# Expert loops of ScalarE and VectorE: two forms of the last block for three, fewer waits, an aligned loop head

## The chip, the cores and the metric

One core of one Trainium2 chip runs one program for the whole layer. The metric is device time in microseconds, from the program's start to its end, and the median of several runs counts. The engines are TensorE (PE, with its weight loads as PEld), VectorE (DVE), ScalarE (ACT), GpSimd (POOL) and SyncE (SP). Each has its own instruction stream, and they meet at semaphores.

## What is computed

1354 tokens of width 256 go through graph attention, and then through a mixture of experts: one shared expert for every token, and 16 routed ones of which each token takes four.

```python
def _swiglu(x, w1, w2, w3):
    a = x @ w1
    return a * jax.nn.sigmoid(a) * (x @ w2) @ w3
gate_out = x @ gate_w + routing_bias
top_v, top_i = jax.lax.top_k(gate_out, K)          # K = 4 of E = 16
chosen = jax.nn.one_hot(top_i, E, dtype=x.dtype).sum(axis=-2)
probs = jax.nn.softmax(jnp.where(chosen > 0, gate_out, NEG), axis=-1)
out = _swiglu(x, sw1, sw2, sw3)
for e in range(E):
    out = out + _swiglu(x, w1[e], w2[e], w3[e]) * (probs * chosen)[..., e:e + 1]
```

The hidden width is 1365. All matrices are float32; the kernel splits each operand into a high and a low part in a shorter format and adds up three products.

## The kernel before

**Tiles and blocks.** The tokens lie in 11 tiles of 128. The shared expert comes first, in four blocks of 3, 3, 3 and 2 tiles. The rows of each routed expert are then gathered, in an order found at run time, and worked off in blocks: as many blocks of two tiles as are needed, then one last block that has two tiles, three tiles, or three of which the last is at most half full. That last sort is called narrow (320 columns in place of 384). In this run there are 22 routed blocks for 16 experts, and most experts in the second half have one block only.

**One block** (`compute`, on each engine) goes through 11 chunks of the hidden width. For chunk c TensorE makes the two up products (12 matmuls, L1241), ScalarE takes silu of the first (L662), VectorE multiplies by the second (L1032, `h_done`), ScalarE rounds the result to its high part (`hh`, L648), VectorE subtracts to get the low part (`hl`, L1022), and two chunks later TensorE makes the down products (L1252, L1256). TensorE may start the up products of chunk c only when `h_done` of chunk c-2 is there: it can be two chunks ahead of VectorE and no more. At the block's end VectorE scales the result by the routing weight (`ysb`, L1067), and POOL adds it to the sums in HBM with an indirect DMA per tile (L504). A block's first VectorE work is a copy of the rows' weights (`meta`, L1016).

**Weights.** In an expert's last block the other engines prepare the next expert's weights, piece by piece: ScalarE the high parts (L587), VectorE and POOL the low ones (L870, L451), SP loads the piece after.

**Control.** How many blocks an expert has is only known at run time. So each engine runs a loop over the experts with branches in it. On VectorE (ScalarE's is built alike): the head of the loop tests for blocks of two tiles (L1086) and runs an inner loop over them (L1087); then it tests which form the last block has (L1092, L1093) and jumps to one of three copies of the block's code, narrow, wide or two tiles; each copy ends in a jump to the end of the loop's body (L1100), which counts and branches back to the head. In the built program VectorE's body has 324 instructions, in this order: head at 0, inner loop from 4 to 63, the test of the form at 65, narrow from 68, wide from 153, two tiles from 238, the end at 322. ScalarE's has 369, and its three copies have 97 each. The last expert stands behind the loop in a copy of its own. TensorE has a loop of its own over the same digits.

Of the kernel before, what the change touches and what calls it, by code (L numbers as in the profile page):

```python
# [9 lines left out]
ALU = mybir.AluOpType  # L10
# [2 lines left out]

P = 128
EPS = 1e-5
ATTN_EPS = 1e-5
TOPK = 4

# [10 lines left out]
def graph_attention_and_routed_experts(nc, x, adjT, w_sa, w_saT, w_gcn, a_cols, attn_cols,  # L29
# [3 lines left out]
    NTOK, D = out.shape  # L33
    NT = x.shape[0] // P
# [4 lines left out]
    NEXP = NE + 1  # L39
    CHUNKS = hidden_chunks(hidden)  # L40
    NC = len(CHUNKS)
# [18 lines left out]
    WIDE = 3  # L60
# [3 lines left out]
    NARROW = BLOCK - P // 2  # L64
# [6 lines left out]
    MAX_ROUTED = TOPK * NTOK // P + 2 * NE  # L71
# [15 lines left out]
    with ExitStack() as ctx:  # L87
# [111 lines left out]
        ysb = esb("ysb", [P, WIDE, D])  # L199
        meta = esb("meta", [P, WIDE, PW - D])  # L200
        dest = esb("dest", [P, WIDE], U32)
        wcol = esb("wcol", [P, WIDE])
        experts.close()

        ps = [ctx.enter_context(nc.psum_tensor(f"bank{i}", [P, 512], F32)) for i in range(8)]
        A_BANK, B_BANK, Y_BANK, X_BANK = (0, 2), (1, 3), (4, 5, 6), 7
# [30 lines left out]
        hh_ready, hl_ready, down_done = sem("hh_ready"), sem("hl_ready"), sem("down_done")  # L237
# [71 lines left out]
        HIGH_AT = {j + FREED: j for j in HIGH_ACT if j + FREED < NC - 1}  # L309
# [31 lines left out]
        def final_kind(eng, regs):  # L341
            return eng.snap(regs[1], min_val=0, max_val=2)
# [70 lines left out]
        def _(pool):  # L413
# [74 lines left out]
            block_no, tile_no = pool.alloc_register("pool_block"), pool.alloc_register("pool_tile")  # L488
# [46 lines left out]
                take_digit(pool, regs)  # L535

            regs = load_words(pool, "pool")
            with pool.Fori(1, NEXP - 1) as e:
                expert(e, e + 1)
            expert(NEXP - 1, None)  # L540

# [1 line left out]
        def _(act):  # L543
# [61 lines left out]
            for n in range(NT):  # L605
# [12 lines left out]
                if n in GROUP_ENDS:  # L618
                    q = GROUP_ENDS.index(n)
# [13 lines left out]
                act.dma_start(sums[first_row:first_row + size * P, :].rearrange("(q p) d -> p q d", p=P),  # L633
                              ysb[:, 0:size, :]).then_inc(y_stored, 16)

            def compute(g, t, size, nxt, first=False, rows_next=True, regs=None, n=None):

                n = n or size * P

                def high(c):  # L640

                    act.wait_ge(h_done, g * NC + (c + 1))
                    if c >= 2:
                        act.wait_ge(down_done, g * NC + (c - 1))
                    elif not first:
                        act.wait_ge(down_done, g * NC)
                    r = CHUNKS[c]
                    act.activation(hh[0:r, c % 2, 0:n], hid[0:r, c % 2, 0:n], ACT.Copy).then_inc(hh_ready, 1)  # L648

                for c in range(NC):  # L650
                    if c == 2 and isinstance(g, int) and g:
                        store_own(g - 1)
                    if c:
                        high(c - 1)

                    act.wait_ge(gate_done, g * NC + (c + 1))
                    if c >= 2:
                        act.wait_ge(hl_ready, g * NC + (c - 1))
                    elif not first:
                        act.wait_ge(hl_ready, g * NC)  # L660
                    r = CHUNKS[c]
                    act.activation(hid[0:r, c % 2, 0:n], ps[A_BANK[c % 2]][0:r, 0:n], ACT.Silu).then_inc(silu_done, 1)  # L662
                    if c == 1 and rows_next:

                        act.wait_ge(xT_psum, g * 2 + 2)
                        if not isinstance(g, int):
                            act.wait_ge(meta_read, g + (1 - NSH))
                        load_rows(t + size)
                    if c == 3 and regs is not None:
                        take_digit(act, regs)  # L670
                    elif c == 3 and isinstance(g, int) and g == NSH - 2:
                        act.wait_ge(counts_ready, 1)
                        regs_read.append(load_words(act, "act"))
                    if nxt is not None and c in HIGH_AT:
                        act.wait_ge(down_done, g * NC + (HIGH_AT[c] + 1))
                        split_high(nxt, HIGH_AT[c])
                    take_x = TAKE_X_FIRST if first else TAKE_X
                    if first and c == 4:

                        act.wait_ge(gshift, 1)  # L680
                        act.activation(top[:, :, 0:TOPK], top[:, :, 0:TOPK], ACT.Exp).then_inc(gexp_ready, 1)
                    if c == take_x[0]:

                        act.wait_ge(xT_ready, g * KD + KD)
                        take_xT(g + 1, 0)
                    if c == take_x[1]:
                        take_xT(g + 1, 1)

                act.wait_ge(up_done, g * NC + NC)
                act.wait_ge(xTf_ready, g * 2 + 4)  # L690
                high_xT(0)
                high(NC - 1)
                for k in range(1, KD):
                    high_xT(k)
                if nxt is not None:
                    for j in HIGH_ACT:
                        if j not in HIGH_AT.values():
                            act.wait_ge(down_done, g * NC + (j + 1))
                            split_high(nxt, j)

            regs_read = []
            for g, size in enumerate(SHARED):
                if g == NSH - 1:
# [3 lines left out]
                        rows_next=g == NSH - 1)  # L707
            store_own(NSH - 1)
            regs, = regs_read
            block_no, tile_no = act.alloc_register("act_block"), act.alloc_register("act_tile")  # L710
            act.reg_mov(block_no, NSH)
            act.reg_mov(tile_no, NT)

            def routed(size, nxt, regs=None, n=None):
                compute(act.snap(block_no, min_val=NSH, max_val=NSH + MAX_ROUTED // 2),
                        act.snap(tile_no, min_val=NT, max_val=NT + MAX_ROUTED - size), size, nxt, regs=regs, n=n)
                act.reg_add(block_no, block_no, 1)
                act.reg_add(tile_no, tile_no, size)

            def expert(nxt):  # L720
                more = blocks_more(act, regs)
                with act.If(more > 0):
                    with act.Fori(0, more):
                        routed(2, None)
                with act.Else():
                    pass
                kind_now = final_kind(act, regs)
                with act.If(kind_now != 1):
                    with act.If(kind_now > 1):
                        routed(WIDE, nxt, regs, NARROW)  # L730
                    with act.Else():
                        routed(WIDE, nxt, regs)
                with act.Else():
                    routed(2, nxt, regs)

            with act.Fori(1, NEXP - 1) as e:
                expert(e + 1)
            expert(None)

        @block.vector  # L740
        def _(dve):
# [266 lines left out]

            ROUTING = {0: norm_late, 1: take_late, 2: choose, 4: count_tiles, 5: count_blocks, 6: find_slots, 7: weigh}

            def compute(g, t, size, e, nxt, regs=None, n=None):

                n = n or size * P
                if e is not None:

                    dve.tensor_copy(meta[:, :, :], xg[:, :, D:PW]).then_inc(meta_read, 1)  # L1016
# [39 lines left out]
                if e is None:  # L1056

                    dve.wait_ge(y_stored, g * 16 + 16)
                    for q in range(size):
                        dve.tensor_tensor(ysb[:, q, :], ps[Y_BANK[q]][:, 0:D], xres[:, t + q, :], ALU.add)\  # L1060
                            .then_inc(y_taken, 1)
                else:

                    dve.wait_ge(meta_ready, g + (1 - NSH))
                    for q in range(size):
                        m = min(P, n - q * P)
                        dve.tensor_scalar(ysb[0:m, q, :], ps[Y_BANK[q]][0:m, 0:D], wcol[0:m, q:q + 1], None, ALU.mult)\  # L1067
                            .then_inc(y_taken, 1)

            regs_read = []  # L1070
# [2 lines left out]
            regs, = regs_read  # L1073
# [1 line left out]
            dve.reg_mov(block_no, NSH)  # L1075
            dve.reg_mov(tile_no, NT)

            def routed(size, e, nxt, regs=None, n=None):
                compute(dve.snap(block_no, min_val=NSH, max_val=NSH + MAX_ROUTED // 2),
                        dve.snap(tile_no, min_val=NT, max_val=NT + MAX_ROUTED - size), size, e, nxt, regs=regs, n=n)  # L1080
                dve.reg_add(block_no, block_no, 1)
                dve.reg_add(tile_no, tile_no, size)

            def expert(e, nxt):
                more = blocks_more(dve, regs)
                with dve.If(more > 0):  # L1086
                    with dve.Fori(0, more):  # L1087
                        routed(2, e, None)
                with dve.Else():
                    pass  # L1090
                kind_now = final_kind(dve, regs)
                with dve.If(kind_now != 1):  # L1092
                    with dve.If(kind_now > 1):  # L1093
                        routed(WIDE, e, nxt, regs, NARROW)
                    with dve.Else():
                        routed(WIDE, e, nxt, regs)
                with dve.Else():
                    routed(2, e, nxt, regs)

            with dve.Fori(1, NEXP - 1) as e:  # L1100
                expert(e, e + 1)
            expert(NEXP - 1, None)

        @block.tensor
# [345 lines left out]
```

## Time and profile before

| | us |
|---|---|
| median of 3 runs | 1029.27 |
| lowest, highest | 1026.43, 1030.04 |
| the profiled execution | 1036.1 |
| its span, first to last instruction | 1034.3 |
| TensorE busy in it | 917.2 |
| VectorE, ScalarE, POOL busy | 561.3, 461.9, 290.3 |

The profile comes from one execution, so sums of its durations are made against 1036.1. An idle stretch of an engine is put down to what ended it. "issue" means that the engine waited for nothing that the profile shows. Branches and register instructions belong to an engine's sequencer, are marked q behind its name, and don't count as busy. The routed blocks run from about 300 us to the end.

### The profile page before, as it was taken

What the parts mean: (1) busy time and instruction counts of PE and PEld (TensorE: products, weight loads), DVE (VectorE), ACT (ScalarE), POOL (GpSimd) and SP (SyncE); (2) the same over time, 40 slices, a digit from 0 to 9 for tenths busy, and PEclk for the clock granted to TensorE, in tenths of its full rate; (3) what the DMA queues carried; (4) which work ended last, traced back from release to release, by engine and by line L of the source; (5) the groups of instructions that cost most, each with busy time, mean ns of one, the idle gap of its engine ahead of it and who ended that gap; (6) DMA issues with size and microseconds to landing.
All of it is one profiled execution on the core that took longest, in us unless ns stands there. A gap on an engine that the chain in (4) does not pass through costs nothing. (4 is left out here: it accounts for less than half of the span.)

```text
span 1034.3 us, 19923 instructions
## 1 busy us (share of the span) xinstructions
PE 917.2 (89%) x6356; PEld 888.3 (86%) x6356; DVE 561.3 (54%) x1197; ACT 461.9 (45%) x927; POOL 290.3 (28%) x238
## 2 busy tenths in 40 slices
PE   4999998999999899959997799999589959899893
PEld 4888888999999899959996799999579959899893
DVE  5376688834474544536554565655256435545562
ACT  2564233433454533526453453635256435444541
POOL 4000220277031131152205413230531451342351
PEclk9999998999999999989998889999898988889997
DMA  9971214033161431355235643534455554554312
GB/s 348 286 188 53 70 45 164 34 124 104 33 182 38 123 77 26 90 136 143 63 90 124 165 139 83 135 84 103 123 145 145 143 133 130 143 136 125 72 28 69
DMA packets 63042, 120.06 MB, mean 116 GB/s; under 512 B 7072, under 2 KB 36136, under 8 KB 62832
## 3 DMA queue, kind: packets, MB, share of 16 engines
q1 hardware_dynamic: 42224, 94.75, 31.2%
q0 software_dynamic: 9968, 12.61, 7.2%
q10 hardware_dynamic: 10672, 11.09, 3.7%
q14 instruction: 160, 1.31, 0.5%
q8 instruction: 18, 0.29, 0.1%
HBM read 93.49 MB, written 26.32 MB: 116 GB/s over the span
## 5 line engine op out<-in xcount | busy, mean ns | idle before, releaser
L1241 PE MATMUL bank<-xTh,w_high 128*128 128x256 f32 (+4 forms) x1144 | 269.1, 318 | 83.6 <-DVE hid L1032 52.5
L451 POOL TENSOR_TENSOR w_low<-stage,w_high 128x768 fp32r<-128x768 f32 x72 | 126.0, 1759 | 516.1 <-DVE xTl L864 389.9
L1241 PEld LDWEIGHTS bank<-xTh,w_high 128*128 128x128 f32 (+1 forms) x1144 | 190.0, 197 | 90.8 <-DVE hid L1032 54.5
L1241 PE MATMUL bank<-xTh,w_low 128*128 128x256 f32 (+4 forms) x1144 | 259.8, 310 | 0.0
L1241 PE MATMUL bank<-xTl,w_high 128*128 128x256 f32 (+4 forms) x1144 | 257.5, 308 | 0.5 <-DVE xTl L864 0.5
L1022 DVE TENSOR_TENSOR hl<-hid,hh 128x256 fp32r<-128x256 f32 (+5 forms) x286 | 156.9, 548 | 172.4 <-ACT hh L648 172.2
L648 ACT ACTIVATE hh<-hid 128x256 fp32r<-128x256 f32 (+5 forms) x286 | 128.4, 449 | 244.9 <-PE bank L1256 131.6
L1241 PEld LDWEIGHTS bank<-xTh,w_low 128*128 128x128 f32 (+1 forms) x1144 | 195.0, 197 | 0.5
L1241 PEld LDWEIGHTS bank<-xTl,w_high 128*128 128x128 f32 (+1 forms) x1144 | 193.3, 196 | 1.3 <-DVE xTl L864 0.9
L1032 DVE TENSOR_TENSOR hid<-hid,bank 128x256 f32<-128x256 f32 (+5 forms) x286 | 131.6, 460 | 115.8 <-PE bank L1241 112.9
L662 ACT ACTIVATE hid<-bank 128x256 f32<-128x256 f32 (+5 forms) x286 | 118.3, 414 | 141.2 <-PE bank L1241 91.9
L1252 PE MATMUL bank<-w_low,hh 128*128 128x256 f32 (+1 forms) x682 | 178.8, 287 | 0.0
L1252 PE MATMUL bank<-w_high,hh 128*128 128x256 f32 (+1 forms) x682 | 176.5, 283 | 0.0
L1252 PEld LDWEIGHTS bank<-w_low,hh 128*128 128x128 f32 (+1 forms) x682 | 128.1, 188 | 1.1
L1256 PE MATMUL bank<-w_high,hl 128*128 128x256 f32 (+1 forms) x682 | 128.2, 283 | 0.5 <-DVE hl L1022 0.5
L587 ACT ACTIVATE w_high<-stage 128x768 fp32r<-128x768 f32 x149 | 123.2, 837 | 11.7 <-issue 11.7
L1252 PEld LDWEIGHTS bank<-w_high,hh 128*128 128x128 f32 (+1 forms) x682 | 127.9, 188 | 0.0
L504 POOL DMA_INDIRECT token_sums<-ysb,dest x51 | 80.1, 1571 | 158.4 <-DVE ysb L1067 106.3
L870 DVE TENSOR_TENSOR w_low<-stage,w_high 128x768 fp32r<-128x768 f32 x115 | 113.8, 990 | 0.1
L1256 PEld LDWEIGHTS bank<-w_high,hl 128*128 128x128 f32 (+1 forms) x682 | 99.7, 188 | 0.7 <-DVE hl L1022 0.7
L1016 DVE COPY meta<-xg 128x51 f32<-128x51 f32 x22 | 4.4, 202 | 107.5 <-issue 107.5
L479 POOL DMA_INDIRECT expert_inputs<-xn,slot_i x44 | 45.7, 1039 | 48.2 <-DVE xn L1006 35.1
(160 smaller groups left out, 706.2 us busy)
## 6 DMA issues: line engine op xcount, KB each, us to landing
stage<-in_w_ffn SPq DMA_DIRECT2D x170, 384.0 KB, 3.2
expert_inputs<-fill SPq DMA_DIRECT2D x19, 546.0 KB, 13.2
xg<-expert_inputs ACTq DMA_DIRECT2D x23, 409.5 KB, 4.2
adj_sb<-in_adjT SPq DMA_DIRECT2D x1, 7744.0 KB, 24.0
stage<-in_w_ffn SPq DMA_DIRECT2D x17, 304.0 KB, 2.9
out<-token_sums SPq DMA_DIRECT2D x1, 1354.0 KB, 6.0
token_sums<-ysb ACTq DMA_DIRECT2D x3, 384.0 KB, 3.2
token_sums<-ysb,dest POOLq DMA_INDIRECT x51, 4.1
```

The source lines that it names most:

```text
L451: pool.tensor_tensor(piece(WL, j), raw(e, j), piece(WH, j).bitcast(F32), ALU.subtract).then_inc(low_pool, 1)
L479: pool.indirect_dma_start(out=xs[:, :], out_offset=bass.IndirectOffsetOnAxis(ap=slot_i[0:r, k, n:n + 1], axis=0), in_=xn[0:r, n, :], in_of ...
L504: pool.indirect_dma_start(out=sums[:, :], out_offset=bass.IndirectOffsetOnAxis(ap=dest[:, q:q + 1], axis=0), in_=ysb[:, q, :], in_offset=N ...
L587: act.activation(piece(WH, j), raw(e, j), ACT.Copy).then_inc(high_act, 1)
L648: act.activation(hh[0:r, c % 2, 0:n], hid[0:r, c % 2, 0:n], ACT.Copy).then_inc(hh_ready, 1)
L662: act.activation(hid[0:r, c % 2, 0:n], ps[A_BANK[c % 2]][0:r, 0:n], ACT.Silu).then_inc(silu_done, 1)
L870: dve.tensor_tensor(piece(WL, j), raw(e, j), piece(WH, j).bitcast(F32), ALU.subtract)\
L1022: dve.tensor_tensor(hl[0:r, c % 2, 0:n], hid[0:r, c % 2, 0:n], hh[0:r, c % 2, 0:n].bitcast(F32), ALU.subtract).then_inc(hl_ready, 1)
L1032: dve.tensor_tensor(hid[0:r, c % 2, 0:n], hid[0:r, c % 2, 0:n], ps[B_BANK[c % 2]][0:r, 0:n], ALU.mult)\
L1241: last = pe.matmul(ps[bank[c % 2]][0:r, 0:n], w[:, o:o + r], x[:, k, 0:n], start=(s == 0), stop=(s == len(terms) - 1))
L1252: pe.matmul(ps[y][0:b - a, 0:D], hh[0:r, c % 2, a:b], w[0:r, o:o + D], start=(c == 0 and s == 0), stop=False)
L1256: last = pe.matmul(ps[y][0:b - a, 0:D], hl[0:r, c % 2, a:b], WH[0:r, o:o + D], start=False, stop=(c == NC - 1))
```

## The change

Of ScalarE's and VectorE's code three things change; TensorE's and SP's stay as they were, and TensorE still knows three forms of the last block.

- The narrow form goes. A narrow block now runs the wide form's code on these two engines, on 384 columns where it was 320.
- ScalarE loses two waits that an earlier wait of the same engine already covers: for `hl_ready` at every chunk from the second, and for `down_done` ahead of the rounding of a weight piece.
- The loop over the experts is placed by the loader so that its first instruction is at a multiple of 256 instructions, on POOL too, and so is the copy of the last expert behind it on ScalarE and VectorE. What lies between is jumped over.

VectorE's body then has 238 instructions (head 0, inner loop from 4, test at 65, wide from 67, two tiles from 152, end at 236), ScalarE's 229.

```diff
+FETCH_BLOCK = 256
...
-            with pool.Fori(1, NEXP - 1) as e:
+            with nc.Fori(1, NEXP - 1, engines=[pool.engine], head_slot={pool.engine: 0}) as e:
...
                     act.wait_ge(gate_done, g * NC + (c + 1))
-                    if c >= 2:
-                        act.wait_ge(hl_ready, g * NC + (c - 1))
-                    elif not first:
+                    if c == 0 and not first:
                         act.wait_ge(hl_ready, g * NC)
...
                     if nxt is not None and c in HIGH_AT:
-                        act.wait_ge(down_done, g * NC + (HIGH_AT[c] + 1))
                         split_high(nxt, HIGH_AT[c])
...
-                kind_now = final_kind(act, regs)
-                with act.If(kind_now != 1):
-                    with act.If(kind_now > 1):
-                        routed(WIDE, nxt, regs, NARROW)
-                    with act.Else():
-                        routed(WIDE, nxt, regs)
+                with act.If(final_kind(act, regs) != 1):
+                    routed(WIDE, nxt, regs)
                 with act.Else():
                     routed(2, nxt, regs)
 
-            with act.Fori(1, NEXP - 1) as e:
+            with nc.Fori(1, NEXP - 1, engines=[act.engine], head_slot={act.engine: 0}) as e:
                 expert(e + 1)
+            act.addr_align(FETCH_BLOCK, max_nops=0)
             expert(None)
...
-                        m = min(P, n - q * P)
-                        dve.tensor_scalar(ysb[0:m, q, :], ps[Y_BANK[q]][0:m, 0:D], wcol[0:m, q:q + 1], None, ALU.mult)\
+                        dve.tensor_scalar(ysb[:, q, :], ps[Y_BANK[q]][:, 0:D], wcol[:, q:q + 1], None, ALU.mult)\
...
-            with dve.Fori(1, NEXP - 1) as e:
+            with nc.Fori(1, NEXP - 1, engines=[dve.engine], head_slot={dve.engine: 0}) as e:
                 expert(e, e + 1)
+            dve.addr_align(FETCH_BLOCK, max_nops=0)
             expert(NEXP - 1, None)
```

VectorE before, the end of the inner loop and the test of the last block's form, with the start of the narrow copy behind it:

```order
L1067 TENSOR_SCALAR ysb<-bank,wcol 128x256 x2
L1081 ISA
L1087 COMPARE_AND_BRANCH
L1086 UNCONDITIONAL_BRANCH
L1092 COMPARE_AND_BRANCH
L1093 COMPARE_AND_BRANCH
L1079 ISA
L1016 COPY meta<-xg 128x51
L1030 ISA
L1032 TENSOR_TENSOR hid<-hid,bank 128x320
```

The same place of VectorE after:

```order
L1061 TENSOR_SCALAR ysb<-bank,wcol 128x256 x2
L1075 ISA
L1081 COMPARE_AND_BRANCH
L1080 UNCONDITIONAL_BRANCH
L1085 COMPARE_AND_BRANCH
L1073 ISA
L1011 COPY meta<-xg 128x51
L1025 ISA
L1027 TENSOR_TENSOR hid<-hid,bank 128x384
```

One of the two tests is gone, and what stands behind it is the wide copy, on 384 columns.

ScalarE before, from the end of the last copy (two tiles) over the end of the loop's body to the copy of the last expert:

```order
L717 ISA
L733 UNCONDITIONAL_BRANCH
L736 REGISTER_ALU
L736 COMPARE_AND_BRANCH
L722 COMPARE_AND_BRANCH
L723 UNCONDITIONAL_BRANCH
```

The same place of ScalarE after:

```order
L715 ISA
L727 UNCONDITIONAL_BRANCH
L730 REGISTER_ALU
L730 COMPARE_AND_BRANCH
L732 ISA
L720 COMPARE_AND_BRANCH
L721 UNCONDITIONAL_BRANCH
```

The new row L732 is the alignment: the loader puts what follows it at the next multiple of 256 instructions.

## Rows read from the trace of the kernel before

**Rows 1.** The page's busy time by engine, share of the span, instructions:
```profile
PE 917.2 (89%) x6356; PEld 888.3 (86%) x6356; DVE 561.3 (54%) x1197; ACT 461.9 (45%) x927; POOL 290.3 (28%) x238
```

**Rows 2.** Waits of the whole span: waiting group, releaser: us in total, times, longest.
```profile
DVE meta L1016 <- issue: 107.5, 15, 12.1
...
PE bank L1241 <- DVE hid L1032: 52.5, 9, 10.1
PE bank L1241 <- issue: 30.1, 22, 5.2
```

**Rows 3.** VectorE's sequencer, 445 to 460 us, by line: duration ns, first and last start.
```profile
L1093 DVEq COMPARE_BRANCH  x1: 47/47/47, 445.5 to 445.5; - x1
...
L1100 DVEq COMPARE_BRANCH  x1: 63/63/63, 448.8 to 448.8; - x1
L1100 DVEq FUSED_REGOPS  x1: 47/47/47, 452.9 to 452.9; - x1
...
L1086 DVEq COMPARE_BRANCH  x1: 74/74/74, 453.0 to 453.0; - x1
...
L1092 DVEq COMPARE_BRANCH  x1: 56/56/56, 455.5 to 455.5; - x1
...
L1079 DVEq FUSED_REGOPS  x1: 40/40/40, 458.6 to 458.6; - x1
```

**Rows 4.** The page's DMA queues for instructions: packets, MB, share of 16 engines.
```profile
q14 instruction: 160, 1.31, 0.5%
q8 instruction: 18, 0.29, 0.1%
```

**Rows 5.** Windows, one undisturbed block each: us, busy time (count) by engine, PEclk, DMA.
```profile
388.53:413.32 24.79, 24.41 (x204) 24.16 (x205) 11.51 (x31) 10.19 (x26) 3.11 (x2) 1.00 0.16 27
644.14:670.24 26.10, 24.41 (x204) 24.14 (x205) 18.10 (x39) 16.61 (x35) 4.16 (x3) 1.00 0.51 132
695.84:729.29 33.45, 32.03 (x238) 31.78 (x238) 20.10 (x40) 18.08 (x35) 4.37 (x3) 1.00 0.41 104
511.30:548.41 37.11, 35.81 (x238) 35.38 (x238) 21.43 (x39) 19.48 (x35) 4.44 (x3) 1.00 0.37 93
```

**Rows 6.** Windows, blocks behind a late VectorE, in four classes, with their sums:
```profile
446.25:484.88 38.63, 26.91 (x204) 26.45 (x205) 17.48 (x38) 16.73 (x35) 13.40 (x10) 0.87 0.53 133
...
sum 116.46, PE 81.43 PEld 80.04 DVE 52.08 ACT 50.32 POOL 40.25; mean PE 27.14 PEld 26.68 DVE 17.36 ACT 16.77 POOL 13.42
...
583.54:618.11 34.57, 28.45 (x204) 27.99 (x205) 18.14 (x36) 16.73 (x35) 11.78 (x9) 0.85 0.54 145
...
sum 139.37, PE 112.41 PEld 110.55 DVE 73.42 ACT 66.62 POOL 49.18; mean PE 28.10 PEld 27.64 DVE 18.35 ACT 16.65 POOL 12.29
...
802.75:838.16 35.41, 33.64 (x237) 33.12 (x238) 19.24 (x37) 18.10 (x35) 11.17 (x9) 0.96 0.51 140
912.20:952.19 39.99, 38.62 (x238) 38.19 (x238) 21.66 (x37) 19.43 (x35) 11.47 (x9) 0.92 0.45 125
952.19:993.35 41.16, 37.58 (x238) 36.83 (x238) 20.65 (x36) 19.49 (x35) 13.08 (x10) 0.96 0.24 58
...
670.24:695.84 25.60, 24.75 (x205) 24.27 (x205) 13.28 (x28) 9.86 (x26) 10.71 (x8) 1.00 0.33 87
sum 78.05, PE 76.56 PEld 75.55 DVE 40.61 ACT 30.25 POOL 31.96; mean PE 25.52 PEld 25.18 DVE 13.54 ACT 10.08 POOL 10.65
```

**Rows 7.** Groups by form, VectorE's multiply: count | busy, mean ns | idle before.
```profile
L1032 DVE TENSOR_TENSOR hid<-hid,bank 128x384 f32<-128x384 f32 x60 | 33.1, 552 | 36.7 <-PE bank L1241 36.7
...
L1032 DVE TENSOR_TENSOR hid<-hid,bank 128x320 f32<-128x320 f32 x40 | 19.5, 487 | 22.2 <-PE bank L1241 22.2
```

**Rows 8.** Scatters: issue to landing (page), a third tile's issue and VectorE's reading (timeline).
```profile
token_sums<-ysb,dest POOLq DMA_INDIRECT x51, 4.1
...
459.36 1.57 POOL L504 DMA_INDIRECT token_sums<-ysb,dest  x1 [0.82 <-DMA token_sums<-ysb,dest]
...
660.96 0.16 DVE L1049 CAST dest<-meta 128x3 uint32<-128x3 f32 x1
```

More of the change, by code:

```diff
@@ L634, in store_own, with compute @@
                               ysb[:, 0:size, :]).then_inc(y_stored, 16)
-            def compute(g, t, size, nxt, first=False, rows_next=True, regs=None, n=None):
-                n = n or size * P
+            def compute(g, t, size, nxt, first=False, rows_next=True, regs=None):
+                n = size * P
                 def high(c):
@@ L712, in _, with routed @@
             act.reg_mov(tile_no, NT)
-            def routed(size, nxt, regs=None, n=None):
+            def routed(size, nxt, regs=None):
                 compute(act.snap(block_no, min_val=NSH, max_val=NSH + MAX_ROUTED // 2),
-                        act.snap(tile_no, min_val=NT, max_val=NT + MAX_ROUTED - size), size, nxt, regs=regs, n=n)
+                        act.snap(tile_no, min_val=NT, max_val=NT + MAX_ROUTED - size), size, nxt, regs=regs)
                 act.reg_add(block_no, block_no, 1)
@@ L1009, in _, with compute @@
             ROUTING = {0: norm_late, 1: take_late, 2: choose, 4: count_tiles, 5: count_blocks, 6: find_slots, 7: weigh}
-            def compute(g, t, size, e, nxt, regs=None, n=None):
-                n = n or size * P
+            def compute(g, t, size, e, nxt, regs=None):
+                n = size * P
                 if e is not None:
@@ L1076, in _, with routed @@
             dve.reg_mov(tile_no, NT)
-            def routed(size, e, nxt, regs=None, n=None):
+            def routed(size, e, nxt, regs=None):
                 compute(dve.snap(block_no, min_val=NSH, max_val=NSH + MAX_ROUTED // 2),
-                        dve.snap(tile_no, min_val=NT, max_val=NT + MAX_ROUTED - size), size, e, nxt, regs=regs, n=n)
+                        dve.snap(tile_no, min_val=NT, max_val=NT + MAX_ROUTED - size), size, e, nxt, regs=regs)
                 dve.reg_add(block_no, block_no, 1)
@@ L1090, in expert @@
                     pass
[L1091 to L1096, printed above, removed]
+                with dve.If(final_kind(dve, regs) != 1):
+                    routed(WIDE, e, nxt, regs)
                 with dve.Else():
                     routed(2, e, nxt, regs)
-            with dve.Fori(1, NEXP - 1) as e:
+            with nc.Fori(1, NEXP - 1, engines=[dve.engine], head_slot={dve.engine: 0}) as e:
                 expert(e, e + 1)
+            dve.addr_align(FETCH_BLOCK, max_nops=0)
             expert(NEXP - 1, None)
```

## The prediction, made before the changed kernel ran

> **What bounds the kernel now.** I read the busy times first: TensorE works 89% of the span, no other engine over 54% [rows 1]. So what TensorE loses is what can be won, and the waits say where it loses: 52.5 us in nine waits for VectorE's multiply, up to 10.1 us each, and 30.1 us in 22 short ones that nothing released [rows 2]. The reader should then ask why VectorE is late, and the answer is the first row of that view: 15 times, at the first work of a block, it sat idle for 107.5 us in all and up to 12.1 us, and waited for nothing that the profile shows.
>
> The sequencer's own rows tell what it did in one of these [rows 3]. It branches out of the narrow copy at 445.5 us, and the next instruction, the end of the body, runs 3.3 us later. It branches back at 448.8, and the head runs at 452.9. From the head's test at 453.0 it takes 2.5 us to the test of the form, and from there, at 455.5, 3.1 us to the two-tile copy. Between two instructions that follow each other there is next to nothing; each of these steps is a taken branch to code that lies 170, 322, 65 and 172 instructions away. The chip moves instructions over queues of their own while that happens, 1.31 MB in 160 packets on one and 0.29 MB in 18 on the other [rows 4]. I read the four steps as four fetches of code that had to come from memory, about 3 us each. The depth of the idle time then says how many fetches a change of expert has: about 12, 9, 6 and 3 us occur.
>
> The Trainium skill describes this: by "Runtime: NRT & Kernel Launch", section "Instruction fetch mechanics", most engines hold 512 instructions in blocks of 256, the next block is fetched ahead, and a taken branch to anything else stalls. The trace agrees on the stall and not on the block: 1.31 MB over 160 packets is 8192 bytes each, where the page has 16 KiB, and two fetches in a row, at distances of 65 and 172, can't both leave a block of 256. With blocks of half that size both can. By either size a body under 256 instructions that starts on a multiple of 256 lies in the fewest blocks it can, one or two.
>
> **What the loss is for TensorE.** It may be two chunks ahead, so it covers the first 3 us or so of VectorE's lateness. Beyond that it stops, and after a stop it runs for a while at a lower clock: the mean granted clock of the blocks behind such a stop is 0.85 or 0.87, and 1.00 in the undisturbed ones [rows 5, 6]; of the two levels, 1.2 and 2.4 GHz, they get the lower one for a part of the block. Both are in a block's period, from its first matmul to the next block's. So I compare periods with those of undisturbed blocks of the same kind [rows 5]: two tiles with the same expert following 24.79 us, two tiles with another expert following 26.10 (TensorE's own branches, 1.7 us, are in it and stay), narrow 33.45, wide 37.11.
>
> **The change part by part.**
> - *Fetches at two-tile blocks behind a three-tile one* (four fetches each; the blocks from 446.25, 729.29 and 838.16 us): 116.46 - 3 x 26.10 = 38.2 us [rows 5, 6].
> - *Fetches at two-tile blocks behind a two-tile one* (three each; from 548.41, 583.54, 767.71 and 877.57; the first is behind a wide block, whose end needed no fetch): 139.37 - 4 x 26.10 = 35.0 us.
> - *Fetches at three-tile blocks* (two each): 35.41 - 33.45 + 39.99 - 37.11 + 41.16 - 37.11 = 8.9 us.
> - *Blocks with one fetch* (from 484.88, 618.11 and 670.24, where the inner loop comes first): 78.05 - 3 x 24.79 = 3.7 us. Together 85.8 us in 13 changes of expert.
> - *What of this goes.* I take all of it. Aligned, head, inner loop, tests and both copies lie in 238 and 229 instructions. A code store that holds three blocks of the size the packets show, the two of the body and one fetched ahead, never has to fetch again inside the loop. That more than two are held I infer: VectorE's inner loop reaches from 4 to 63, the head and the test at 65 are in different blocks by the 2.5 us between them, so the loop most likely crosses the border, and still the second pass, the window from 388.53, shows no loss. TensorE's one gap of 5.2 us at 357 us is its own and stays.
> - *Entering the loops* is a taken jump over the padding on ScalarE and VectorE, which need not be fetched ahead. Between 0 and what a block with one fetch lost, 3.7 / 3 = 1.2 us, on TensorE. I take 1.0, since that is the nearest case. The way into the last expert's copy leads to the block just behind the loop; I take no difference.
> - *384 columns for 320.* The multiply takes 552 ns for 487 [rows 7], the other three operations per chunk are alike. In a narrow block TensorE needs about 32.0 / 11 = 2.9 us per chunk [rows 5], and VectorE is busy 20.1 us of 33.5, so 65 ns more per operation lies beside it. Only the chain at a block's end shows: three operations in line, 0.2 us, in four narrow blocks: 0.7 us. The upper bound is one operation in each chunk: 4 x 11 x 0.065 = 2.9 us.
> - *The waits left out* were met before their turn; their sequencer time is beside ScalarE's own idle half. Nothing, either way. If that cover were gone they could only have cost. *POOL's alignment*: its body is short and it is busy 28%; nothing.
>
> Sum: 85.8 - 1.0 - 0.7 = 84.1 us off. Against the profiled 1036.1 that gives 952.0. The median lies 6.8 us below the profiled time; I take the same 84 us off it: 1029.3 - 84.1 = **945 us**. If all of the 6.8 were stalls that are shorter without the profiler, it would be 952.
>
> **What is late next.** With VectorE on time, the scatter is the nearest thing behind it. In a three-tile block's wake POOL issues the third tile's scatter 13.1 us after the next block's start (459.36 against 446.25), it lands about 4.1 us later, 17.2 [rows 8], and VectorE asks for it at 16.8 us (660.96 against 644.14) before it reads its next `dest`. That wait was hidden by the stall. It costs VectorE up to about 1 us in three or four blocks, less than the two chunks that TensorE has in hand. If the cover fails, 4 us.
>
> **Rivals.**
> 1. *One fetch is left at each change* (a block fetched ahead pushes out the loop's first): VectorE is 3 us late, as in the one-fetch blocks, which lost 1.2 us each. 13 x 1.2 = 16: 961 us. For it: the branch back always fetched before. Against: the body then reached over more blocks.
> 2. *Two fetches are left.* Worked out from rows: if the store holds two blocks of 8192 bytes, the branch back to the head and the one from the test to the two-tile copy, which lies in the second half, both fetch. The three-tile blocks with two fetches lost 8.9 / 3 = 3.0 us each; 13 x 3.0 = 39: 984 us. Against it stands the inner loop. The Trainium skill speaks for it: "Advanced Engine Details and Errata", section "ISA Cache", says there are only two cache lines; taken with its own line of 256 instructions, which the packets contradict, it would give no fetch and my forecast.
> 3. *It becomes slower.* One mechanism: the head isn't where the change says, because the loader counts from another origin, and the store is small. The body then crosses two borders, and every change has three fetches. Four blocks with three lost 35.0 / 4 = 8.8 us each; 13 x 8.8 = 114 in place of 86: 1029 + 28 = 1057 us. It decides from the loss per change on: under 6.6 us (86 / 13) the change is faster, and that lies between two fetches and three.
> 4. *It doesn't do what it says*, and the fetches stay as they are in number: 1029 us. The body is shorter by 86 instructions even then, which speaks against it.
>
> **How the numbers follow.** Forecast 0.82, rival 1 0.07, rival 2 0.06, rivals 3 and 4 together 0.05. The predicted time is the forecast's. Its own range runs from 938 (no cost of entry, the stalls somewhat longer than I could compare) to 957 (952 from above, with the scatter and the upper bound of the columns). To leave out no more than 2 in 10 I take in rival 1: 937 to 965. A measurement of this kernel can tell about 0.5%, 5 us. Faster by more than that: forecast, rivals 1 and 2, and a part of rival 4, 0.96; within it 0.02; slower 0.02.
>
> **What would show it.** The wait of `meta` for "issue", 107.5 us, should be under 20, with no single one over 4. TensorE's waits for the multiply should be gone, its short "issue" waits should stay at 25 to 30 us. The instruction packets on the larger queue should fall from 160 to a third or less, since the loops no longer fetch. Two-tile blocks with a new expert behind them should all take 26 us, at a granted clock of 1.00. Wrong would be: a remaining idle time of 3 or 6 us at each change (rivals 1, 2), seen as time between the branch back and the head, or between the test and the two-tile copy; or fetches gone and TensorE waiting for `rows_moved` or for a weight piece.

## The result: 975 us, faster, but 30 us short of the forecast

| | us |
|---|---|
| before, median of 4 runs | 1029.65 |
| after, median of 4 runs (972.5 to 975.9) | 975.41 |
| ratio after / before, 95% interval | 0.947 (0.944 to 0.949) |
| profiled execution before, after | 1036.1, 975.2 |
| forecast, with its range | 945 (937 to 965) |

The change took 54 us off, where 84 were forecast, and the time lies outside the range. Here is the page of the changed kernel, its busy times and its instruction queues, which answer to [rows 1] and [rows 4]:

```profile
PE 894.3 (92%) x6356; PEld 866.3 (89%) x6356; DVE 583.3 (60%) x1197; ACT 464.4 (48%) x927; POOL 300.9 (31%) x238
...
q8 instruction: 18, 0.29, 0.1%
q14 instruction: 19, 0.16, 0.1%
```

The larger queue carries 19 packets where it carried 160: the loops no longer fetch. VectorE's sequencer shows the same at the change of expert that [rows 3] showed before (lines have moved: L1100 is now L1090, L1092 is L1085, L1079 is L1073; by line, duration ns, first and last start):

```profile
L1090 DVEq COMPARE_BRANCH  x1: 72/72/72, 446.2 to 446.2; - x1
L1090 DVEq FUSED_REGOPS  x1: 47/47/47, 446.5 to 446.5; - x1
...
L1085 DVEq COMPARE_BRANCH  x2: 47/52/56, 445.9 to 446.9; - x2
...
L1073 DVEq FUSED_REGOPS  x1: 47/47/47, 447.1 to 447.1; - x1
```

The two rows of L1085 are the jump out of the copy that the narrow block used (445.9 us) and the test of the form (446.9). From that jump over the branch back to the first instruction of the two-tile copy at 447.1 it takes 1.2 us, where it took 13.1. Now the waits of the changed kernel (waiting group, releaser: us in total, times, longest):

```profile
DVE dest L1044 <- DMA token_sums<-ysb,dest: 22.6, 4, 6.2
...
DVE meta L1011 <- issue: 5.6, 3, 3.1
...
PE bank L1232 <- issue: 29.1, 22, 3.9
PE bank L1247 <- DVE hl L1017: 12.8, 5, 3.6
```

The 107.5 us of idle time at `meta` are 5.6, and of TensorE's 52.5 us of waiting for the multiply 1.5 are left. In their place stands a wait that [rows 2] did not have: VectorE waits four times, 22.6 us in all, for scatters to land before it may write the next `dest`, and TensorE stops behind it for `hl` (12.8 us in five waits, 12.3 of them in these four blocks). The four are the two-tile blocks behind a three-tile one. Their windows, and that of a two-tile block behind a two-tile one (569.81), to be read beside the first class of [rows 6] and the second row of [rows 5] (the one from 539.76 was in the second class):

```profile
446.86:477.68 30.82, 25.94 (x205) 25.45 (x205) 20.10 (x38) 16.34 (x35) 15.56 (x10) 0.94 0.58 160
539.76:569.81 30.05, 25.94 (x205) 25.46 (x205) 19.77 (x37) 16.35 (x35) 15.70 (x10) 0.94 0.60 162
706.39:738.41 32.02, 27.09 (x205) 26.68 (x205) 19.33 (x37) 16.32 (x35) 14.13 (x10) 0.89 0.59 158
797.95:829.38 31.43, 26.21 (x205) 25.74 (x205) 20.49 (x38) 16.22 (x35) 14.90 (x10) 0.95 0.57 161
sum 124.32, PE 105.17 PEld 103.33 DVE 79.68 ACT 65.22 POOL 60.29; mean PE 26.29 PEld 25.83 DVE 19.92 ACT 16.30 POOL 15.07
...
569.81:595.89 26.08, 24.39 (x205) 24.13 (x205) 19.89 (x36) 16.57 (x35) 12.75 (x9) 1.00 0.68 194
```

Block 569.81 reached the forecast 26.1 us to the hundredth. The four others are 124.32 - 4 x 26.10 = 19.9 us over it. The timeline of the changed kernel in one of them (start, us, engine, what, idle before and releaser):

```profile
456.32 2.13 POOL L505 DMA_INDIRECT token_sums<-ysb,dest  x1 [2.06 <-PE bank L1247]
...
460.01 1.63 POOL L452 TENSOR_TENSOR w_low<-stage,w_high 128x608 fp32r<-128x608 f32 x1
...
461.81 2.10 POOL L505 DMA_INDIRECT token_sums<-ysb,dest  x1 [0.16 <-issue]
...
469.90 0.17 DVE L1044 CAST dest<-meta 128x3 uint32<-128x3 f32 x1 [5.90 <-DMA token_sums<-ysb,dest]
...
470.55 0.79 PE L1247 MATMUL bank<-w_high,hl 128*128 128x256 f32 x2 [3.19 <-DVE hl L1017]
```

The third tile's scatter is issued at 461.81, and VectorE goes on at 469.90, 8.1 us later. Why so late is seen on SP's queue and in the window between the two:

```profile
461.80 2.99 SPq L381 DMA_DIRECT2D stage<-in_w_ffn  x5
...
461.80:469.90 8.10, 5.56 (x48) 5.35 (x46) 2.20 (x5) 2.88 (x6) 2.10 (x1) 1.00 0.79 240
```

At 461.80, within 10 ns of the scatter, SP begins to issue five weight loads of 384 KB in a row, and the core moves 240 GB/s until the scatter has landed. SP waits for the weight pieces in their order. The next one is POOL's and is done at 461.64. Those that come after it in SP's order are VectorE's: two were finished at 457.0 and 459.4 and had been waiting, two more are finished at 462.5 and 464.0. So SP's backlog is let go in the moment in which POOL, a step further, issues the scatter. In the other three blocks it is the same: five loads begin 0.0 to 0.4 us before the third tile's scatter, and VectorE goes on 7.3, 8.6 and 7.9 us after it.

### The profile page after: what moved, and what is told of

Its sections match the earlier page's. It is cut to its first block and busy times, and to the rows that moved or that the text cites. A ratio compares the mean times of both kernels' runs of the same rounds, so it can differ in the third digit from the quotient of the medians.

```text
span 973.1 us, 19558 instructions
## 1 busy us (share of the span) xinstructions
PE 894.3 (92%) x6356; PEld 866.3 (89%) x6356; DVE 583.3 (60%) x1197; ACT 464.4 (48%) x927; POOL 300.9 (31%) x238
## 5 line engine op out<-in xcount | busy, mean ns | idle before, releaser
L1232 PE MATMUL bank<-xTh,w_high 128*128 128x256 f32 (+4 forms) x1144 | 260.0, 309 | 31.6 <-issue 29.1
L1017 DVE TENSOR_TENSOR hl<-hid,hh 128x256 fp32r<-128x256 f32 (+3 forms) x286 | 173.2, 606 | 159.6 <-ACT hh L649 159.5
L1232 PE MATMUL bank<-xTh,w_low 128*128 128x256 f32 (+4 forms) x1144 | 252.8, 303 | 0.0
L649 ACT ACTIVATE hh<-hid 128x256 fp32r<-128x256 f32 (+3 forms) x286 | 130.8, 457 | 228.3 <-DVE hid L1027 121.9
L1232 PEld LDWEIGHTS bank<-xTh,w_high 128*128 128x128 f32 (+1 forms) x1144 | 182.5, 189 | 37.1 <-issue 33.7
L1027 DVE TENSOR_TENSOR hid<-hid,bank 128x256 f32<-128x256 f32 (+3 forms) x286 | 134.2, 469 | 126.2 <-PE bank L1232 123.3
L1232 PEld LDWEIGHTS bank<-xTh,w_low 128*128 128x128 f32 (+1 forms) x1144 | 187.5, 189 | 0.5
L1232 PEld LDWEIGHTS bank<-xTl,w_high 128*128 128x128 f32 (+1 forms) x1144 | 186.5, 189 | 1.3 <-DVE xTl L859 0.9
L661 ACT ACTIVATE hid<-bank 128x256 f32<-128x256 f32 (+3 forms) x286 | 120.1, 420 | 96.4 <-PE bank L1232 95.5
L1247 PE MATMUL bank<-w_high,hl 128*128 128x256 f32 (+1 forms) x682 | 128.5, 283 | 12.8 <-DVE hl L1017 12.8
L1206 PE MATMUL bank<-node,e_sb 128*128 128x257 f32 x242 | 53.1, 379 | 0.0
```

Source lines behind the costliest of these rows:

```text
L1017: dve.tensor_tensor(hl[0:r, c % 2, 0:n], hid[0:r, c % 2, 0:n], hh[0:r, c % 2, 0:n].bitcast(F32), ALU.subtract).then_inc(hl_ready, 1)
L1027: dve.tensor_tensor(hid[0:r, c % 2, 0:n], hid[0:r, c % 2, 0:n], ps[B_BANK[c % 2]][0:r, 0:n], ALU.mult)\
L1206: last = pe.matmul(ps[i % 3][:, 0:D + 1], e_sb[:, n, i * P:(i + 1) * P], node[:, n, :], start=(n == 0), stop=(n == NT - 1))
L1232: last = pe.matmul(ps[bank[c % 2]][0:r, 0:n], w[:, o:o + r], x[:, k, 0:n], start=(s == 0), stop=(s == len(terms) - 1))
L1247: last = pe.matmul(ps[y][0:b - a, 0:D], hl[0:r, c % 2, a:b], WH[0:r, o:o + D], start=False, stop=(c == NC - 1))
```

## Experiments: what the fetches depend on

All times are medians, and all ratios are to the kernel before, measured beside it. The kernel before took 1028.5, 1030.7 and 1031.3 us beside three groups of these runs, so a difference of 3 us between two of them says little by itself.

**The heads at slot 128.**

```diff
-engines=[act.engine], head_slot={act.engine: 0}
+engines=[act.engine], head_slot={act.engine: 128}
```

(on POOL and VectorE alike)

> The changed kernel with its three loop heads at instruction 128 of a 256-instruction line in place of 0. Small-block theory (code is fetched in blocks of 128 instructions, as the 8192-byte packets say, and four blocks are held): the body lies in two blocks as before, nothing is fetched inside the loop, 975 us within 0.5%, or up to 3 us less where entering the loop becomes nearer. Large-block theory (blocks of 256, two held): the body crosses a border at 256, each change of expert fetches about twice, 990 to 1010 us and over 100 instruction packets on the larger queue.

978.4 us (0.950, 0.947 to 0.954), 20 packets on the larger queue. No fetches in the loop, though VectorE's body now reaches from 128 to 366 and crosses 256. That is as the small-block theory had it; alone it doesn't prove it, since two blocks of 256 that both stay would do the same. The 3 us over the changed kernel lie in the last block. The copy of the last expert now begins 146 instructions behind the end of VectorE's loop, at 512, where it began 18 behind it; VectorE is idle for 4.7 us before it, and the block takes 29.0 us where it took 25.8.

**The heads at slot 64.** The same edit with 64.

> The heads at instruction 64: the body lies in three blocks of 128, or crosses no border of 256 by much (64 to 302). Four small blocks held (three of the body and one fetched ahead): no fetch in the loop, 975 us within 0.5%. Three small blocks held: the block fetched ahead pushes out the head's, one or two fetches per change, 985 to 1005 us. Large blocks: as the same, 990 to 1010 us.

979.2 us (0.953, 0.949 to 0.956), 24 packets. With small blocks the body lies in three, and none of them is fetched again at a change of expert inside the loop: VectorE's `meta` waits are 8.5 us in all, 2.8 at the entry of the loop and 4.6 before the last expert's copy, which begins at 512 here too.

**No alignment.** Head slots and both `addr_align` taken out of the changed kernel: two forms and fewer waits are left.

```diff
-            with nc.Fori(1, NEXP - 1, engines=[act.engine], head_slot={act.engine: 0}) as e:
+            with act.Fori(1, NEXP - 1) as e:
                 expert(e + 1)
-            act.addr_align(FETCH_BLOCK, max_nops=0)
             expert(None)
```

> The changed kernel without any alignment: two forms and fewer waits alone. Four small blocks held: VectorE's and ScalarE's bodies reach over three blocks wherever they start (238 + 127 = 365, under 384), no fetches in the loop, 975 us within 0.5%, perhaps 1 to 2 us less because no padding is jumped on entry. Two large blocks: both bodies most likely cross a border, 985 to 1010 us.

972.2 us (0.947, 0.943 to 0.951), 17 packets. The shorter body does all of it without alignment: by ratio the two kernels are the same.

**Alignment alone.** The same lines put into the kernel before, with its three forms and all its waits.

> The kernel before with the alignment alone: three forms, bodies of 324 and 369 instructions. Four small blocks held: aligned, both bodies lie in three blocks, with the one fetched ahead four; no fetches in the loop, 975 us within 1%. Two large blocks, or fewer small ones: the branch back and the jumps past a copy still fetch, 990 to 1030 us.

979.4 us (0.952, 0.949 to 0.955), 26 packets. The alignment alone does nearly all of it too. So the two halves of the change don't add up; either is enough to end the fetches in the loop.

**Three forms with the heads at slot 64.** The last kernel with 64 for 0: VectorE's body then ends at 388, 4 instructions past 384, and ScalarE's at 433.

> The kernel before with three forms and all waits, its loop heads at instruction 64. The bodies reach to 388 and 433, so they lie in four blocks of 128 where the run with heads at 0 had three. If four blocks are held, one of them fetched ahead, the fetches are back: 1015 to 1035 us and 130 to 170 packets. If more are held: 975 to 985 us.

1041.8 us (1.012, 1.007 to 1.018): 1.2% slower than before, and 7 us above the range that was expected; the packets are inside theirs. Its page and waits have everything back:

```profile
q14 instruction: 166, 1.36, 0.5%
...
DVE meta L1018 <- issue: 123.9, 17, 12.0
...
PE bank L1244 <- DVE hid L1034: 66.7, 15, 9.5
```

This run settles the size. In blocks of 256 instructions both bodies lie in two blocks with the heads at 0 and at 64 alike, and a body in two such blocks ran without fetches with two forms and the heads at 128, though there the whole two-tile copy lies in the second; nothing should have changed. In blocks of 128 they lie in three and in four. Bodies in three blocks don't fetch (heads at 0 here, heads at 64 in the kernel with two forms), bodies in four do. If one block is fetched ahead, that makes four blocks of 128 instructions that are held. That part is inferred: three held and none ahead would fit these runs too. Why the kernel before fetched follows only by this count: VectorE's 324 instructions lie in three blocks when the head is at most 60 past a border, ScalarE's 369 when it is at most 15, and nobody had placed the heads. No run shows where they lay.

**The covered waits.** The kernel without alignment, with ScalarE's waits for `hl_ready` and `down_done` put back.

> The changed kernel without alignment, with ScalarE's covered waits put back, so that only the two forms are left of the change. The waits are met before their turn: 972 us within 0.5%, as without them.

972.3 us (0.942, 0.940 to 0.945) where 972.2 (0.947) was measured without them. They cost nothing that can be told.

## Experiments: what the forecast missed

**The wait for the scatters at chunk 10.**

```diff
-        TAKE_META = 7
+        TAKE_META = 10
```

> The changed kernel with VectorE's wait for the scatters (rows_moved) and its reading of the next dest moved from chunk 7 to chunk 10. Scatter theory (the 20 us lost in the four two-tile blocks behind a three-tile one come from VectorE standing in its queue behind this wait at chunk 7): the scatters have landed by then, those blocks take 26 us, 975 - 20 = 955 us. Rival (TensorE lacks something else there, such as a weight piece of POOL or the slower engines' own work): 970 to 976 us.

961.7 us (0.934, 0.931 to 0.936): 13.7 us of the 20. VectorE's wait for `dest` is down to 0.7 us, and TensorE's for `hl` to 1.2 us. The block behind the first three-tile one takes 27.0 us, the three others 26.2 to 26.7. So these four blocks gave back 18.2 us of the 19.9, and the cause is the one named. What was forecast and didn't come was lost in other blocks, against the changed kernel: 1.6 us in that from 725.93, 1.7 in that from 813.79, 1.0 in the second and third routed block together. Here are two of one kind of this kernel, two tiles with another expert ahead and behind (windows: us, busy times, granted clock, DMA share, GB/s):

```profile
562.92:589.11 26.19, 24.49 (x204) 24.19 (x205) 19.63 (x36) 16.57 (x35) 13.52 (x9) 1.00 0.64 187
725.93:754.04 28.11, 26.01 (x205) 25.72 (x205) 19.99 (x36) 16.76 (x35) 12.91 (x9) 0.94 0.64 178
```

Both start behind an idle TensorE, 1.70 and 1.71 us long, its own branches. In the second the clock was then at the lower level for a part (mean 0.94), and it takes 1.9 us more. The block from 813.79 is like it (28.3 us). The wide one from 842.04 has 38.7 us at 0.96, as the changed kernel has, where [rows 5] has 37.1; in the run with all three edits, below, it is at 1.00 behind the same gap of 2.2 us, and takes 37.2. Why the clock falls in some of them and not in others, behind equal gaps, these runs don't show.

**The third scatter first.**

```diff
-                for q in range(size):
+                add_tile(0)
+                if nxt is not None:
+                    split_late(nxt, HIGH_POOL[0])
+                for q in range(1, size):
                     add_tile(q)
-                    if nxt is not None and q < len(HIGH_POOL):
-                        split_late(nxt, HIGH_POOL[q])
+                if nxt is not None:
+                    split_late(nxt, HIGH_POOL[1])
```

> The changed kernel with the third tile's scatter issued ahead of the preparation of the last weight piece on POOL, so that it is under way before the queue of weight loads is let go; VectorE's wait stays at chunk 7. Collision theory (the scatter is late because five weight loads start in the same microsecond): the third scatter lands in 4 to 5 us in place of 8, VectorE waits 0 to 2 us in place of 5 to 6, 975 - 15 = 960 us, 957 to 964. Rival (it is late because it is issued late or its descriptors are made slowly): still over 7 us, 972 to 977 us; or the last piece is late for TensorE at chunk 10, 975 to 980.

959.9 us (0.933, 0.930 to 0.935). The scatter goes out at the same time in the block as before, but ahead of the weight loads (timeline of this kernel):

```profile
462.00 1.56 POOL L505 DMA_INDIRECT token_sums<-ysb,dest  x1 [3.07 <-DMA token_sums<-ysb,dest]
...
465.78 0.22 DVE L1047 CAST dest<-meta 128x3 uint32<-128x3 f32 x1 [1.93 <-DMA token_sums<-ysb,dest]
...
466.14 1.86 SPq L381 DMA_DIRECT2D stage<-in_w_ffn  x3
```

It lands within 3.8 us in place of 8.1, and in the other three blocks in 3.9, with VectorE's wait still at chunk 7. It is issued 15.1 us into the block, where it was 15.0. So it was the collision, not the time of issue. The scatter's own instruction on POOL takes 1.56 us and took 2.10; that is 0.5 of the 4.3 us. The order of two steps on POOL was worth 15 us.

**The kernel before with the wait at chunk 10.**

> The kernel before with the wait for the scatters at chunk 10 and nothing else. If that wait was hidden behind the code fetches: 1029 us within 0.5%. If the scatter was already a cost of its own: 1010 to 1020 us.

1032.5 us (1.001, 0.999 to 1.004): nothing. The same edit gives 14 us once the fetches are gone and nothing while they are there; the cost was under the stall.

**Alignment and the wait, three forms.** The kernel before, aligned at 0, with `TAKE_META = 10`.

> The kernel before with its three forms and all its waits, aligned, and the wait for the scatters at chunk 10. If the bodies' length doesn't matter once they lie in three blocks: 979 less the 14 us that this wait gave in the changed kernel, 965 us, 961 to 968.

965.1 us (0.936, 0.933 to 0.938), 14.3 us under the aligned one with the wait at 7 (17 by the ratios). The wait is worth about the same in the other kernel.

**No alignment, the wait at chunk 10.**

> The changed kernel without the alignment and with the wait for the scatters at chunk 10, the version that should be fastest: 972 - 20 = 952 us. If the wait isn't what costs: 968 to 974 us.

959.1 us (0.931, 0.928 to 0.934), where 952 was expected: the 20 us don't come here either. Against the aligned kernel with the same wait it is 961.7 - 959.1 = 2.6 us, and the windows of its first and its last routed block show where (the aligned one has 26.44 and 25.77 us there):

```profile
298.93:323.85 24.92, 24.39 (x205) 24.13 (x205) 13.07 (x27) 9.86 (x26) 7.97 (x6) 1.00 0.31 94
916.39:940.80 24.41, 24.41 (x204) 24.15 (x204) 13.03 (x29) 10.05 (x26) 12.83 (x9) 1.00 0.22 34
```

So the alignment costs about 1.5 us at the jump into the loop and 1.4 at the one into the last expert's copy. The medians of the changed kernel with and without it (975.4 and 972.2, the same ratio of 0.947) don't tell it by themselves.

**All three.** No alignment, scatter first, wait at chunk 10.

> Three edits on the changed kernel: no alignment, the third scatter ahead of the last weight piece, and the wait for the scatters at chunk 10. If the two remedies for the scatter are remedies for one cause, they don't add up: 957 us, 955 to 960, where each alone with and without alignment gave 959 to 962. If they are two causes: under 950 us.

959.2 us (0.929, 0.927 to 0.932). The remedies are for one cause and don't add up. 959 us is the best of the study, 16 us under the changed kernel. Three kernels reach it alike: this one, the one without alignment with the wait at chunk 10 (959.1), and the changed kernel with the scatter first and nothing else (959.9).

## Why the prediction was wrong

**What held.** The reading of the idle time as code fetches, four, three, two or one per change; that all of them go; the period without them, 26.08 us for 26.10 in the blocks from 569.81 and 622.01; TensorE's own short waits, 29.1 us where 25 to 30 were named; no single idle time at `meta` over 4 us (the longest is 3.1); the cost of 384 columns, since the narrow block from 672.83 takes 33.56 us for 33.45.

**What was mis-sized, against the profiled execution.** 952.0 was forecast, 975.2 came, 23.2 us more:

| step of the sum | forecast | measured |
|---|---|---|
| "what is late next", the wait for the scatter | 0, and 4 us if the cover fails | 19.9 |
| entering the loops | 1.0 | 26.43 - 24.76 = 1.7 in the first routed block |
| clock in the wide block from 855.97 | 0 | 38.54 - 37.11 = 1.4 |
| last block, behind the second aligned copy | 0 | 25.8 for 24.5, 1.2 |

The windows of the last three in the changed kernel, and one more block; the last two lines are the first and the last routed block of the kernel before:

```profile
855.97:894.51 38.54, 37.22 (x238) 36.79 (x238) 23.26 (x37) 19.42 (x35) 11.03 (x9) 0.96 0.48 128
299.52:325.95 26.43, 24.72 (x204) 24.24 (x205) 12.25 (x28) 9.96 (x26) 7.76 (x6) 1.00 0.30 90
931.14:956.93 25.79, 25.02 (x204) 24.30 (x204) 14.29 (x29) 9.85 (x26) 12.99 (x9) 1.00 0.20 32
595.89:622.01 26.12, 25.92 (x205) 25.66 (x205) 11.49 (x26) 10.18 (x26) 10.79 (x8) 0.93 0.36 86
...
300.59:325.35 24.76, 24.38 (x204) 24.12 (x205) 12.91 (x27) 9.86 (x26) 7.97 (x6) 1.00 0.32 96
993.35:1017.89 24.54, 24.54 (x204) 24.19 (x204) 12.64 (x29) 9.86 (x26) 12.83 (x9) 1.00 0.20 35
```

The four rows of the table are 23.2 over the forecast (19.9 + 0.7 + 1.4 + 1.2), as much as is missing, but they are not the whole list. The block from 595.89 was forecast at 24.79 and took 26.12 at a granted clock of 0.93: what it had lost before was put down to one fetch, and it loses the same without one. The block from 361.84 took 1.2 us more than before, and those from 738.41 and 829.38 are 0.4 and 0.5 over 26.10. Against that stand 1.1 us less ahead of the routed blocks, 1.4 less in the block from 325.95, and 0.5 each in those from 764.87 and 894.51. About 3.5 us on either side cancel, and that is luck.

The first row is the step that failed: "what is late next", which the sum put at nothing. I had named the right wait, the right blocks and the right instruction. Two numbers in it were wrong. The scatter is issued 15.0 us into the block and not 13.1 (461.81 against 446.86), and 14.9 to 15.1 in the other three. The second tile's scatter, which waits for the first to land, already goes out 9.2 to 10.5 us into the block, where it was 8.5. Behind it POOL's rounding of 128x608 takes 2.03 us in two of the four blocks and 1.4 in the other two, where it took 1.26. And I let the scatter land in 4.1 us, the median of [rows 8]; it took 8.1. The median was the wrong number to take even from the trace of before, which has the landing of this very scatter, the one issued at 459.36 (tile `token_sums`, 459 to 466 us):

```profile
DMA to landing us min/median/max: 6.2/6.2/6.2
```

The third tile's scatters behind the other two three-tile blocks landed in 3.9 and 5.9 us (issued at 743.1 and 851.2). With 6.2 it would have landed 19.3 us into the block, more than 2 us after VectorE asks for it. When VectorE isn't late, SP's loads for the expert after next are ready earlier, wait only for POOL's last piece, and leave together with the scatter: before, SP issued one load between 458 and 469 us. 15.0 + 8.1 = 23.1 us after the block's start, against 17.2 forecast and a point of no return near 20.5, when TensorE needs `hl` of chunk 7 (470.55 - 3.19 - 446.86).

**The rest of the 30 us** is the step from the profiled time to the median. The sum was made against 1036.1 and then taken off 1029.3 in full. The profiled execution of before was a long one of its kind: none of the fifteen executions of that kernel beside the last runs took more than 1033.6. With the same fetches, the kernel before with the moved wait was profiled at 1032.45, at its median of 1032.5. What made the one at 1036.1 longer isn't shown. The prediction named the other way itself (952 if all of the 6.8 us were stalls) and chose against it; it makes 7 us of the miss.

**The alternatives.** Rivals 1 and 2, with one or two fetches left at each change, would have given 961 and 984, on either side of what came; neither happened, the packets and the `meta` row exclude both. Rival 3, slower because the bodies cross one border too many, didn't happen in the changed kernel, but the run with three forms at slot 64 is that case, at 1042. The prediction asked for a body in two blocks and one fetched ahead; bodies in three don't fetch either, and so the alignment, one half of the change, was not needed. The range was too narrow because the one thing that was late next was given at most 4 us, from a median landing time and not from the rows of the scatters in question.

## What to carry to other kernels

Idle time in front of an engine's first instruction after a taken branch, with nothing that released it, was code that comes from memory here; count the packets on the instruction queue and the distances of the jumps, and make the loop's body shorter or move its head until the packets stop. When a stall that spaced the work out is taken away, don't take durations of transfers from beside it: ask for each queue what is waiting to be let go, and at which semaphore, since a backlog leaves at once (five loads within 2.7 us here). Take the duration of the very transfer that matters, and not the median of its kind. And put a wait that only protects a buffer as late in the instruction stream as the buffer's first use allows.

## What the runs showed of the hardware

- ScalarE and VectorE get their code in packets of 8192 bytes (1.31 MB in 160). Loop bodies that lie in at most three blocks of 128 instructions ran without a fetch inside the loop (17 to 26 packets in the whole run), and bodies in four had one to four fetches at a change of expert, at about 3 us each (166 packets). With the bodies shifted from three blocks into four the same kernel took 1042 us in place of 979; VectorE's crossed the last border by 4 instructions. That four blocks are held, with one of them fetched ahead, is the reading that fits.
- An indirect scatter of 128 rows landed in 3.8 to 3.9 us where the weight loads were issued behind it, and VectorE, which waited for it, went on 7.3 to 8.6 us after its issue where five loads of 384 KB began with it. Of three such scatters in the kernel before two landed in 5.9 and 6.2 us and one in 3.9.
- After TensorE stood for 1.7 us, its granted clock stayed at the upper level in one block and fell to the lower for a part in another of the same kind, for 1.9 us. What decides it stays open.
- A cast of 128x608 on POOL took 0.9 to 2.03 us in the routed blocks of the changed kernel. VectorE worked during the longest (457.9 us) and during the shortest (305.0), so that alone doesn't explain it. A cast of 128x768 took 1.39 us beside an idle VectorE (450.3 in the kernel before) and 1.39 beside a working one (450.9 in the changed kernel).
